# Self-attention of a decoder kernel: scores computed twice, the second time with keys on partitions

**Profiler page.** One profiled execution on the slowest core, in us unless ns is written; L12 is line 12 of the kernel. 1 busy time (PEld: TensorE's weight loads), 2 busy tenths in 40 slices (PEclk: granted clock), 3 DMA queues, 4 the chain that ended last, 5 costly groups with the idle time before them and its releaser, 6 DMA issues. The chain is left out here.

```text
span 947.9 us, 20381 instructions
## 1 busy us (share of the span) xinstructions
PE 786.3 (83%) x6873; PEld 507.7 (54%) x6873; DVE 598.1 (63%) x1748; ACT 386.1 (41%) x991; POOL 390.4 (41%) x539
## 2 busy tenths in 40 slices
PE   2789999986799999998956974877799999799990
PEld 1466666664555556554534643555345555457870
DVE  3688878874445567766743775887446576555554
ACT  1244444441245555562102341434367777304440
POOL 4000000110435555688763554564234455543550
PEclk9899999997589999998987996999589999879995
DMA  5990000001366100140004959330001111124437
GB/s 175 430 361 2 1 1 0 0 2 41 132 199 230 30 24 25 51 151 8 5 2 116 279 176 327 89 106 2 23 24 46 35 42 46 62 79 121 150 121 266
DMA packets 71487, 94.31 MB, mean 100 GB/s; under 512 B 12183, under 2 KB 62513, under 8 KB 70240
## 3 DMA queue, kind: packets, MB, share of 16 engines
q1 hardware_dynamic: 63376, 82.11, 26.3%
q0 software_dynamic: 8016, 11.00, 3.4%
HBM read 50.04 MB, written 52.77 MB: 108 GB/s over the span
## 5 line engine op out<-in xcount | busy, mean ns | idle before, releaser
L881 ACT ACTIVATE c_e<-bank 128x512 f32<-128x512 f32 x256 | 132.0, 603 | 84.4 <-PE bank L816 58.7
L482 POOL TENSOR_TENSOR rstd<-moments,minus_half 128x1 f32<-128x1 f32 x80 | 47.0, 587 | 218.1 <-DVE moments L476 217.8
L942 DVE TENSOR_REDUCE c_max<-bank 128x2 f32<-128x512 f32 x128 | 83.1, 683 | 65.8 <-PE bank L793 65.7
L769 PE MATMUL bank<-c_e,c_vT 128*32 128x256 f32 x1024 | 70.3, 393 | 4.2 <-DVE c_att L930 4.2
L1509 POOL DMA_INDIRECT xp_dram<-both,m_slot x64 | 63.6, 994 | 23.3 <-issue 18.2
L769 PE MATMUL bank<-c_e,const 128*32 128x256 f32 x1024 | 69.1, 388 | 0.0
L816 PE MATMUL bank<-c_q,c_k 32*128 32x256 f32 x512 | 61.7, 430 | 4.5 <-DVE c_max L942 4.4
L2181 POOL DMA_INDIRECT back_dram<-c_e,t_to x39 | 37.9, 972 | 41.2 <-DVE t_to L2135 29.2
L1021 POOL TENSOR_TENSOR c_q<-c_qm,c_mx 128x512 f32<-128x512 f32 x16 | 20.3, 1266 | 75.7 <-ACT c_mx L903 75.7
L769 PEld LDWEIGHTS bank<-c_e,c_vT 128*32 128x32 f32 x1024 | 27.5, 110 | 42.3 <-issue 31.1
L816 PEld LDWEIGHTS bank<-c_q,c_k 32*128 32x128 f32 x512 | 38.4, 196 | 20.3 <-DVE c_max L942 15.8
(11 more groups left out here) (291 smaller groups left out, 1877.5 us busy)
## 6 DMA issues: line engine op xcount, KB each, us to landing
xp_dram<-c_e SPq DMA_DIRECT2D x8, 2048.0 KB, 21.9
both<-back_dram SPq DMA_DIRECT2D x24, 512.0 KB, 4.2
back_dram<-both SPq DMA_DIRECT2D x16, 512.0 KB, 5.2
wgu<-in_W_gu SPq DMA_DIRECT2D x32, 256.0 KB, 3.5
d_x<-xp_dram SPq DMA_DIRECT2D x39, 128.5 KB
c_vT_in<-in_contextT SPq DMA_DIRECT2D x32, 128.0 KB, 2.2
wdn<-in_W_down SPq DMA_DIRECT2D x32, 128.0 KB, 4.3
xp_dram<-both SPq DMA_DIRECT2D x5, 536.0 KB, 5.8
```

Source lines behind the costliest of these rows:

```text
L482: nc.gpsimd.tensor_tensor(rstd[:, bass.ds(b, 1)], moments[:, b, 1:2], minus_half[:, 0:1], ALU.pow).then_inc(ready or rstd_ready, 1)
L769: mm = nc.tensor.matmul(bank[32 * j:32 * j + 32, pv, den * D:den * D + D], w, c_e[:, b % 2, par, j, half * D:half * D + D], start=(par == ...
L881: nc.scalar.activation(c_e[:, b % 2, par, j, :], bank[:, banks[j], :], ACT.Exp, scale=scale).then_inc(cross["e_ready"], 1)
L942: nc.vector.tensor_reduce(c_max[:, t % 2, 0, :, at:at + 1], bank[:, ring0(t, 8 * par + j), :].rearrange("p (a m) -> p a m", a=2), AX.X, AL ...
```

**Starting point.**

- time, median of three: 949.7 us
- the profiled execution: 949.91 us, span 947.9 us
- TensorE matmul busy, whole span: 786.3 us (83%)
- VectorE busy, whole span: 598.1 us (63%)
- ScalarE busy, whole span: 386.1 us (41%)
- first and last start of the normalised row `a_h` (16 sequences): 16.9 and 171.6 us

**Reference program.**

```
def proj(w):
    return (h @ w.T).reshape(B, T, H, hd).transpose(0, 2, 1, 3)
Q, K, V = (proj(wq), proj(wk), proj(wv))
...
Q = Q * cos + _rotate_half(Q) * sin
K = K * cos + _rotate_half(K) * sin
sb = max(0, min(int(SB_RATIO * T), T))
rb = max(0, min(int(RB_RATIO * T), T - sb))
kidx = jnp.arange(T)
cam = (kidx < sb) | (kidx >= T - rb)
scores = jnp.einsum('bhqd,bhkd->bhqk', Q, K) / np.sqrt(hd).astype(np.float32)
...
probs = jax.nn.softmax(scores, axis=-1)
...
out = jnp.einsum('bhqk,bhkd->bhqd', probs, V)
out = out.transpose(0, 2, 1, 3).reshape(B, T, D) @ wo.T
```

**Modification.** The keys and queries are kept once per parity of the heads, with 32 rows for each pair of heads: ScalarE makes `a_qm`, the queries with the other parity's rows zero, and VectorE makes `a_k`, the keys likewise with one more row of ones. TensorE computes the scores with queries on partitions, VectorE reads the maximum of each head and query from PSUM into `a_top`, TensorE transposes `a_top`, and VectorE makes `a_q1`, the negated queries with the maximum in the row that meets the ones. A second set of matmuls then gives the shifted scores with keys on partitions, and ScalarE's exponential goes from PSUM to `a_pT`. The masked copies of the keys, the subtraction on VectorE, the 16 transposes of the probabilities and their copies go. All steps are written out, and the order of the phases on TensorE, ScalarE and VectorE is another; the normalised row of the next sequence is made near the end of VectorE's step.

```diff
...
-        a_qT = sb("a_qT", [128, 2, KT, T])
-        a_kb = sb("a_kb", [128, 2, KT, HG, NK0])
-        a_max = sb("a_max", [128, H0])
-        a_p = sb("a_p", [128, 2, H0, NK0])
+        a_qm = sb("a_qm", [128, 3, 2, KT, T])
+        a_q1 = sb("a_q1", [128, 2, KT, T])
+        a_k = sb("a_k", [128, 3, 2, KT, NK0])
+        a_top = sb("a_top", [128, 2, KT, 128])
...
-        s_bank = bank[:, 4:8, 0:4 * NK0].rearrange("p b (h k) -> p b h k", h=4)
+        s_bank = bank[:, 4:8, 0:4 * NK0].rearrange("p j (t o k) -> p j t o k", t=KT, o=2)
+        p_bank = bank[0:NK0, 4:8, :].rearrange("p j (t o c) -> p j t o c", t=KT, o=2)
+        QBUF = 3
...
+            def step(n):
+                p0, p1 = n % 2, (n - 1) % 2
+                if live(n, 3):
+                    b = n - 3
+                    pe.wait_ge(a_k_ready, 4 * b + 4)
+                    pe.wait_ge(a_qm_ready, 2 * b + 2)
+                    await_count(pe, a_pT_ready, 4 * (b - 1))
+                    for t in range(KT):
+                        for par in range(2):
+                            for j in range(4):
+                                mm = nc.tensor.matmul(
+                                    s_bank[:, j, t, par, :], head_rows(a_qm[:, b % QBUF, par, t, :], j),
+                                    head_rows(a_k[:, b % QBUF, par, t, :], j), start=True, stop=True,
+                                    tile_position=(32 * j, 0))
+                    mm.then_inc(a_s_in_psum, 1)
...
                 if live(n, 4):
-                    pe.wait_ge(a_p_ready, n - 3)
-                    for h in range(H0):
-                        mm = nc.tensor.transpose(
-                            bank[0:NK0, 4 + h // 4, (h % 4) * T:(h % 4 + 1) * T], a_p[:, p0, h, :],
-                            ident)
-                        if h % 4 == 3:
-                            mm.then_inc(a_pT_in_psum, 1)
+                    b = n - 4
+                    pe.wait_ge(a_max_ready, 2 * b + 2)
+                    await_count(pe, a_add_ready, b)
+                    await_count(pe, a_v_ready, seen(n, 2))
+                    for t in range(KT):
+                        mm = nc.tensor.transpose(bank[:, 2, t * 128:(t + 1) * 128], a_top[:, b % 2, t, :], ident)
+                    mm.then_inc(a_mT_in_psum, 1)
...
-                if live(n, 3):
-                    pe.wait_ge(a_kb_ready, 2 * (n - 2))
-                    pe.wait_ge(a_qT_ready, n - 2)
-                    for q in range(4):
-                        await_count(pe, a_pT_ready, 4 * seen(n, 4) - 3 + q)
-                        mm = nc.tensor.matmul(
-                            s_bank[:, q, :, :], a_qT[:, p1, q // 2, :],
-                            a_kb[:, p1, q // 2, 4 * (q % 2):4 * (q % 2) + 4, :], start=True, stop=True)
-                    mm.then_inc(a_s_in_psum, 1)
...
                 if live(n, 1):
                     pe.wait_ge(a_hT_ready, 3 * n)
...
                     for t in range(KT):
-                        nc.tensor.matmul(bank[:, 1, :], a_hT[:, p1, t, :], wqk[:, t, :],
-                                         start=(t == 0), stop=(t == KT - 1))
+                        mm = nc.tensor.matmul(bank[:, 1, :], a_hT[:, p1, t, :], wqk[:, t, :],
+                                              start=(t == 0), stop=(t == KT - 1))
+                    mm.then_inc(a_raw_in_psum, 1)
+                if live(n, 4):
+                    b = n - 4
+                    pe.wait_ge(a_q1_ready, 2 * b + 2)
+                    await_count(pe, a_max_ready, 2 * seen(n, 3))
+                    for t in range(KT):
+                        for par in range(2):
+                            for j in range(4):
+                                mm = nc.tensor.matmul(
+                                    p_bank[:, j, t, par, :], head_rows(a_k[:, b % QBUF, par, t, :], j),
+                                    head_rows(a_q1[:, par, t, :], j), start=True, stop=True,
+                                    tile_position=(32 * j, 0))
+                    mm.then_inc(a_pT_in_psum, 1)
+                if live(n, 1):
                     await_count(pe, a_v_ready, n - 1)
+                    await_count(pe, a_q1_ready, 2 * (n - 3))
...
+                if live(n, 4):
+                    pe.wait_ge(a_e3_ready, n - 3)
+                    await_count(pe, a_v_ready, seen(n, 1))
+                    await_count(pe, a_q1_ready, 2 * (n - 3))
+                    nc.tensor.matmul(bank[0:NK0, 2, 0:D], spread, a_v[:, n % VBUF, :],
+                                     start=True, stop=True)
+                    mm = nc.tensor.matmul(bank[0:NK0, 2, D:D + 3 * H0], ones[0:NK0, 0:NK0],
+                                          a_e3[:, :, :].rearrange("p a h -> p (a h)"),
+                                          start=True, stop=True)
+                    mm.then_inc(a_spread_in_psum, 1)
...
-            pipeline(pe, step, 8, 4, 6)
+            for n in range(NB + 6):
+                step(n)
...
-                if live(n, 4):
-                    await_count(act, a_o_in_psum, n - 5)
-                    for q in range(4):
-                        act.wait_ge(a_pT_in_psum, 4 * (n - 4) + q + 1)
-                        nc.scalar.copy(a_pT[:, p0, 4 * q:4 * q + 4, :].rearrange("p h c -> p (h c)"),
-                                       bank[0:NK0, 4 + q, :]).then_inc(a_pT_ready, 1)
-                if live(n, 2):
-                    act.wait_ge(a_qkT_in_psum, n - 1)
-                    await_count(act, a_s_in_psum, n - 3)
-                    nc.scalar.copy(a_qT[:, p0].rearrange("p t c -> p (t c)"),
-                                   bank[:, 3, 0:KT * T]).then_inc(a_qT_ready, 1)
...
+                if live(n, 2):
+                    b = n - 2
+                    act.wait_ge(a_qkT_in_psum, b + 1)
+                    await_count(act, a_s_in_psum, b - QBUF + 1)
+                    await_count(act, a_q1_ready, 2 * (b - QBUF + 1))
+                    for par in range(2):
+                        nc.scalar.activation(a_qm[:, b % QBUF, par].rearrange("p t c -> p (t c)"),
+                                             bank[:, 3, 0:KT * T], ACT.Copy,
+                                             scale=table("parity")[:, par:par + 1]).then_inc(a_qm_ready, 1)
+                if live(n, 4):
+                    act.wait_ge(a_pT_in_psum, n - 3)
+                    await_count(act, a_o_in_psum, n - 5)
+                    for j in range(4):
+                        nc.scalar.activation(
+                            a_pT[:, p0].rearrange("p (t j o) c -> p j t o c", t=KT, j=4)[:, j],
+                            p_bank[:, j], ACT.Exp, scale=-HD0 ** -0.5).then_inc(a_pT_ready, 1)
...
-                if live(n, 2):
-                    dve.wait_ge(a_qT_ready, n - 1)
-                    await_count(dve, a_s_in_psum, n - 3)
-                    kT = bank[:, 3, KT * T:2 * KT * T].rearrange("p (t c) -> p t c", t=KT)
-                    for c0, c1, k0 in ((0, SINK, 0), (SINK, NK0, REC0)):
-                        w = c1 - c0
-                        nc.vector.tensor_tensor(
-                            a_kb[:, p0, :, :, c0:c1],
-                            kT[:, :, k0:k0 + w].unsqueeze(2).to_broadcast([128, KT, HG, w]),
-                            key_of_head.unsqueeze(1).unsqueeze(3).to_broadcast([128, KT, HG, w]),
-                            ALU.mult).then_inc(a_kb_ready, 1)
...
-                if live(n, 3):
-                    dve.wait_ge(a_s_in_psum, n - 2)
-                    await_count(dve, a_pT_in_psum, 4 * (n - 4))
-                    count.did(nc.vector.tensor_reduce(
-                        a_max[:, :].rearrange("p (b h) -> p b h", b=4), s_bank, AX.X, ALU.max))
-                    count.sync(dve)
-                    nc.vector.tensor_tensor(
-                        a_p[:, p1].rearrange("p (b h) k -> p b h k", b=4), s_bank,
-                        a_max[:, :].rearrange("p (b h) -> p b h", b=4).unsqueeze(3)
-                        .to_broadcast([128, 4, 4, NK0]), ALU.subtract).then_inc(a_s_shifted, 1)
...
+            def row(b):
+                dve.wait_ge(rstd_ready, b + 1)
+                await_count(dve, a_hT_in_psum, b - 1)
+                nc.vector.tensor_scalar(a_h[:, b % 2, :], x_sb[:, b, :], moments[:, b, 0:1], rstd[:, b:b + 1],
+                                        ALU.subtract, ALU.mult).then_inc(a_h_ready, 1)
+
+            def step(n):
+                p0, p1 = n % 2, (n - 1) % 2
+                if live(n, 5):
+
+                    dve.wait_ge(a_spread_in_psum, n - 4)
+                    sums = bank[0:NK0, 2, D:D + 3 * H0].rearrange("p (a h) -> p a h", a=3)
...
+                if live(n, 6):
+                    dve.wait_ge(a_inv_ready, n - 5)
+                    await_count(dve, a_out_in_psum, n - 7)
+                    nc.vector.tensor_tensor(a_oT[:, p0].rearrange("p t c -> p (t c)"),
+                                            bank[:, 3, 0:KT * T], a_inv[:, :],
```

(174 more changed lines are left out.)

20 lines of the change are left out of this document (removed).

**After the run.** The edit saved 2.7% of the run time.

The changed kernel takes 923.72 us (median of four, 921.96 to 924.48) against 949.77 for the one before in the same comparison: a ratio of 0.9729, 95% interval 0.9707 to 0.9751, or 26 us less. The forecast was 937 with a range down to 926. The profiled execution took 923.31 us with a span of 921.5 (before: 949.91 and 947.9).

A forecast was written before the change was run, and what follows sets the result against it. TensorE was taken to set the pace in self-attention's full part; a new ring through VectorE would hold the step at about 11.2 us instead of 12, some 12 us over 16 steps, giving 937 us, range 926 to 951.

The forecast's parts named there:

- TensorE sets the pace, busy 11.1 of 12 us: Full part of self-attention: TensorE is the limit, busy 22.15 of 24 us, about 11.1 us of a 12 us step.
- TensorE gains about 0.9 us a step: TensorE per step: scores (2.3 us) and 16 transposes (1.9) go; small matmuls (about 2.9) and two transposes (0.4) come.
- VectorE gains about 1.1 us: VectorE per step: masked keys (1.2 us and a small one) and subtraction (1.4) go; shifted queries and keys add about 1.8.
- A ring through VectorE and the spread closes at 11 to 11.4 us: New order: VectorE's 8.6 us, its gaps, the wait for transposed maxima and the spread matmul limit the step, to about 11.2.
- 16 full steps: Self-attention: 16 full steps, each falling from 12 to about 11.2 us, give some 12 us; the stages behind are unchanged.
- The rival, a stall of the ring of maximum, transpose, shifted query and second scores: This ring stalls TensorE, its clock falls, the step becomes 12.5 us, the kernel 957 us; chance of slower 0.14.

**Why the prediction was right in direction and wrong in size.**

The prediction said faster by 13 us: a full step of self-attention would fall from 12 to 11.2 us over 16 steps. It was faster by 26 (949.77 to 923.72 us, ratio 0.9729, interval 0.9707 to 0.9751). Point by point:

- *The main cause.* A step is the time from one sequence's spread matmul to the next. In the full part it fell from 11.86 to 10.19 us because the change lowered two limits that stood 0.2 us apart: TensorE's work with its waits, at 11.85, and behind it a ring of waits (operations of several engines, each waiting for the one before, that come back to the first a step later) through ScalarE and VectorE, at 11.64. TensorE's work in a step fell from 10.93 to 9.72 us and its idle time from 0.93 to 0.47. Less work alone would have given little: with two of four score matmuls left out of the kernel before, TensorE was busy 0.83 us less and the step fell only to 11.64. With the time of the 16 transposes put back into the changed kernel, the step was 11.39 us and the time 945.7: TensorE then had 0.46 us more work than before the change and no idle time at all. So the shorter chains and the new order took away its waits, worth an estimated 0.9 us at the old amount of work, and the work that went gave the rest, down to the ring at 10.19.
- *TensorE sets the pace, busy 11.1 of 12 us.* True, but by 0.2 us only. Leaving VectorE's copy of 12 keys out of the kernel before left the step at 11.85 us; with TensorE relieved first, the same omission lowered it from 11.64 to about 11.44. A busy share of 92% did not show that a second limit stood right behind.
- *TensorE gains about 0.9 us a step.* Its matmul work fell by 1.2 us: the small matmuls cost 35 ns each, where 35 to 55 was assumed. The fall of its idle time came on top.
- *VectorE gains about 1.1 us.* Right: 9.72 to 8.69 us a step, where the forecast left 8.6.
- *A ring through VectorE and the spread closes at 11 to 11.4 us.* This is the step that failed. There is such a ring and it does set the pace: with VectorE's copy of 12 keys left out of the changed kernel the step fell from 10.19 to 9.77 us, where TensorE was busy 23.91 of 24 us. But it measures 10.19. The prediction added to VectorE's 8.6 us another 2.4 to 2.8 for the gaps between its operations, the wait for the transposed maxima and the spread, an estimate that named no row. VectorE's work was right (8.69). The rest is the term that was mis-sized: it measures 1.50 us, 0.86 of them idle time until the spread ends, 0.22 the wait for the transposed maxima and some 0.4 the gaps. This term was too long by about 1 us a step, 10 us over ten full steps. The path differs a little too: the ring that ended last goes from the spread through TensorE's first scores and the transposed maxima, not through the limit and addition, which run beside them; the two branches lie 0.22 us apart.
- *16 full steps.* Only ten steps are full, and they gave 16.6 us. The sum counted the filling of the pipeline (up to the third spread) and its draining (from the thirteenth to the cross-attention) as six more at 0.8 us, 4.8 in all; they gave 3.9 and 7.2. The count itself did no harm: 16 times the measured 1.66 is 26.6, near the 27.7 won before the cross-attention, but that is luck, since the filling and draining gained in other ways. In the filling, the granted clock is part of it as the traces show it. Two stretches of four microseconds, before and then after (columns: stretch, length, then busy us and number for TensorE matmuls, weight loads, VectorE, ScalarE, GpSimd; granted clock, DMA share, GB/s):

```profile
...
24.00:28.00 4.00, 1.83 (x9) 0.91 (x8) 2.54 (x6) 0.94 (x4) 1.70 (x2) 0.96 0.93 393
28.00:32.00 4.00, 3.89 (x8) 1.48 (x6) 1.40 (x3) 0.40 (x4) 0.00 (x0) 0.62 1.08 459
...
```

```profile
...
24.00:28.00 4.00, 3.11 (x13) 1.90 (x12) 2.74 (x4) 1.26 (x5) 2.28 (x3) 1.00 0.94 393
28.00:32.00 4.00, 3.60 (x42) 2.02 (x40) 3.46 (x10) 1.20 (x6) 0.00 (x0) 1.00 1.05 438
...
```

In the kernel before, TensorE had been busy for 1.83 of the 4 us of the first stretch, and the granted clock of 0.62 in the second is mostly the lower of its two levels (1.2 and 2.4 GHz); in the changed kernel it had been busy for 3.11, and the clock is at the upper level. The projection of queries and keys at 27.4 us takes 3.40 us in the first and 1.88 in the second. In the draining, TensorE of the kernel before sat idle ahead of the transposes of probabilities, a phase that is gone (start, duration, and in brackets the idle time and what ended it):

```profile
...
202.72 1.94 PE L497 MATMUL bank<-const,a_p 128*76 128x128 f32 x16 [1.79 <-ACT a_p L602]
...
```

With the time of the 16 transposes put back into the changed kernel the draining took 42.3 us, nearly the 43.0 before the change, which fits, but those transposes wait for other things than the old ones did. The cause of the filling's gain is read from the two traces and was not tried; the same filling differs from trace to trace by about 3 us.

- *The rival, a stall of the ring of maximum, transpose, shifted query and second scores.* It did not come: VectorE waited 0.22 us a step for the transposed maxima, and TensorE's granted clock was 1.00 from 72 to 168 us.
- *The steps written out.* With this part alone the kernel took 946.2 us (ratio 0.9977, interval 0.9954 to 1.0000) and the step was 11.77 us: it is a side matter of the gain.

What stays open is which cut shortened the old ring most: the cheaper keys, the subtraction that went, the spread's own bank, or the next row's transposes that no longer wait for the addition of the same step. The runs show that VectorE's masked keys were in it; the others were not tried one by one, nor was the new order with the old way of computing the scores.

**What to carry to other kernels.**

When an engine is 92% busy, look for what stands right behind it before pricing its relief: take a microsecond of its work away, and see how far the step follows. A forecast for a reordered pipeline should walk one step along the chain and take every wait and gap in it from a row of a trace: here the engine's work was forecast within 0.1 us, and the waits laid on top without a row were 1 us too long. Count the full steps, and give the filling and draining a term of their own.

**What the hardware showed that was not expected.**

In the changed kernel TensorE stood still for 1.95 us between two transposes at 54.4 us, with no wait that the profile shows, while the DMA engines were busy all the time (DMA share 1.07); the granted clock was 0.57 of full in the next stretch of four microseconds, and that step took 13.29 us instead of 10.2. The two transposes (start, duration, and in brackets the idle time and what ended it):

```profile
...
54.05 0.30 PE L489 MATMUL bank<-const,a_top 128*128 128x128 f32 x1
...
56.30 0.36 PE L489 MATMUL bank<-const,a_top 128*128 128x128 f32 x1 [1.95 <-issue]
...
```

The two stretches of four microseconds, columns as in those above:

```profile
...
52.00:56.00 4.00, 2.35 (x39) 1.73 (x39) 1.43 (x6) 1.42 (x5) 0.00 (x0) 1.00 1.07 442
56.00:60.00 4.00, 3.70 (x11) 2.80 (x12) 3.31 (x9) 0.84 (x2) 0.00 (x0) 0.57 0.95 401
...
```

What held TensorE there is not known. A packet of the DMA queue that carries instructions moved between 54.0 and 54.5 us, but such packets pass every few microseconds, mostly without a stop, and no run here shows a link. That step was about 3 us longer than a full one, so the gain of the filling would probably have been larger without the stop.
